# Four graph layers: the flag for the general path formed in the second layer, and no barrier at the end

## The edit

`ck` runs once, for turn 1, in the second layer: the matmul adds into a column of the PSUM bank `adj1` that is not used there, and VectorE copies it to `overi` ahead of the split of `x2`. The block around the fast path and the barrier behind it are gone. Each order is cut in two; between the parts each engine waits for `over_c` and loads `overi`. After its last part each engine branches by itself to `general` or `finish`, TensorE's branch with a hint placed ahead of its last part; the sync engine branches after it has issued both stores and waits for them in `finish`.

```diff
@@ orders of the work (cut)
...
-    c3@0 c2@1 c4@0 c3@1 c4x@1 c4@1 c6@0 c6@1 ck@0"""
+    kw:... b1@1 kw:7@0 b2x@1 ck@1 b2@1 kw:8@0 ... ax:1@1 ax:2@1"""
+TENSOR_LAST = """
+    c3@0 c2@1 c4@0 c3@1 c4x@1 c4@1 c6@0 c6@1"""
...
-    n0q@1 rt:0@1 b1e@1 n1q@1 rt:1@1 e2:0@1 e2:1@1 o2e@0 c2e@0 o2e@1 y2e@0 c2e@1 n2q@0 rt:2@0 y2e@1 n2q@1 rt:2@1
-    n3q@0 rt:3@0 n3q@1 rt:3@1"""
+    n0q@1 rt:0@1 b1e@1 n1q@1 rt:1@1 e2:0@1 e2:1@1 o2e@0"""
+SCALAR_LAST = """
+    c2e@0 o2e@1 y2e@0 c2e@1 n2q@0 rt:2@0 y2e@1 n2q@1 rt:2@1 n3q@0 rt:3@0 n3q@1 rt:3@1"""
...
-    r1@0 r2@0 tr:1-0-10@1 so:0-18@0 nx:0@1 so:18-36@0 nx:1@1 r1@1 so:36-42@0 r2@1 so:42-66@0 so:0-24@1 wg:0@0
-    wg:1@0 so:24-30@1 wg:2@0 so:30-66@1 wg:0@1 wg:1@1 wg:2@1 nx:2@0 nx:2@1 ep@0 nx:3@0 ep@1 nx:3@1 ck@0"""
+    r1@0 r2@0 tr:1-0-10@1 so:0-18@0 nx:0@1 so:18-36@0 nx:1@1 ck@1 r1@1 so:36-42@0 r2@1 so:42-66@0 so:0-24@1 wg:0@0
+    wg:1@0 so:24-30@1 wg:2@0 so:30-66@1 wg:0@1 wg:1@1 wg:2@1"""
+VECTOR_LAST = """
+    nx:2@0 nx:2@1 ep@0 nx:3@0 ep@1 nx:3@1"""
@@ -327,6 +331,11 @@
         xo = each("xo", [128, G, D])
 
         steps, ends = plan_sort()
+        far = {}
+
+        def near_end(engine):
+
+            far[engine] = engine.mark_branch_hint_location()
 
 
         C = G * D
@@ -435,7 +444,7 @@
 
         noted = dict(g0=count_fill("g0", 2 * G, "slot0"), g2=count_fill("g2", 2 * PAIRS, "slot2"),
                      wr=count_fill("w", len(WFILLS), "weighed"))
-        run(TENSOR_ORDER, {n: noted.get(n, lambda t, *which: None) for n, _, _ in parse(TENSOR_ORDER)})
+        run(TENSOR_ORDER + TENSOR_LAST, {n: noted.get(n, lambda t, *which: None) for n, _, _ in parse(TENSOR_ORDER + TENSOR_LAST)})
 
 
         def store(sp, t):
@@ -454,9 +463,6 @@
             sp.dma_start(rowsel[0:64, :], sel_rows).then_inc(rowsel_in, 16)
             sp.dma_start(table[0:32, :, :, :].rearrange("p k a d -> p (k a d)"), tables).then_inc(table_in, 16)
             sp.dma_start(own_loop[:, :], adj_diag).then_inc(loops_in, 16)
-            for n in range(TURNS):
-                store(sp, Turn(n))
-            sp.wait_ge(stored, 16 * TURNS)
 
 
         def tensor_steps(pe):
@@ -774,6 +780,8 @@
             def c4x(t):
 
                 pe.wait_ge(s["x2"], given(t))
+                if t.n == TURNS - 1:
+                    pe.wait_ge(over_c, 1)
                 spread_bias(PA[t.b][:, 0:C], 3, G)
                 add(PA[t.b][:, 0:C], ident, flat(x2[t.b][:, :, :]))
 
@@ -805,8 +813,8 @@
             def ck(t):
 
                 pe.wait_ge(over_a, 1)
-                pe.wait_ge(s["xo"], given(t))
-                new(PQ[t.b][0:1, 0:1], excess[:, 3:4], ones_f).then_inc(over_b, 1)
+                pe.wait_ge(s["x1"], given(t))
+                add(PA[t.b][0:1, 511:512], excess[:, 3:4], ones_f).then_inc(over_b, 1)
 
             def general0(t):
 
@@ -1071,8 +1079,6 @@
             act.dma_start(constb[:, :], consts_b).then_inc(constb_in, 16)
             act.dma_start(biases_less[:, :], biases).then_inc(bias_in, 16)
             act.dma_start(wpre[:, :], w_pre).then_inc(w_pre_in, 16)
-            run(SCALAR_ORDER, scalar_steps(act))
-
 
         def gpsimd_steps(pool):
             V = nc.gpsimd
@@ -1525,7 +1531,7 @@
             def ck(t):
 
                 dve.wait_ge(over_b, 1)
-                V.tensor_copy(overi[0:1, :], PQ[t.b][0:1, 0:1]).then_inc(over_c, 1)
+                V.tensor_copy(overi[0:1, :], PA[t.b][0:1, 511:512]).then_inc(over_c, 1)
 
             def restart():
                 dve.wait_ge(s["chain_dve"], count[0])
@@ -1600,31 +1606,37 @@
                         me=me, we=we, tr=tr, za=za, zb=zb, ep=ep, nx=nx, r1=r1, r2=r2, so=so, wg=wg,
                         z2=z2_, z3=z3_, ck=ck, general0=general0, general2=general2)
 
-        with nc.Block() as block:
-            @block.sync
-            def _(sp):
-                sync_fast(sp)
-
-            @block.vector
-            def _(dve):
-                run(VECTOR_ORDER, vector_steps(dve))
-
-            @block.tensor
-            def _(pe):
-                run(TENSOR_ORDER, tensor_steps(pe))
-
-            @block.scalar
-            def _(act):
-                scalar_fast(act)
-
-            @block.gpsimd
-            def _(pool):
-                run(GPSIMD_ORDER, gpsimd_steps(pool))
-
-
-
+        pe_part, act_part = tensor_steps(nc.tensor), scalar_steps(nc.scalar)
+        pool_part, dve_part = gpsimd_steps(nc.gpsimd), vector_steps(nc.vector)
+        sync_fast(nc.sync)
+        scalar_fast(nc.scalar)
+        run(VECTOR_ORDER, dve_part)
+        run(TENSOR_ORDER, pe_part)
+        run(SCALAR_ORDER, act_part)
+        run(GPSIMD_ORDER, pool_part)
+
+
+
+        for engine in (nc.sync, nc.scalar, nc.gpsimd, nc.vector, nc.tensor):
+            engine.wait_ge(over_c, 1)
         any_over = nc.values_load(overi[0:1, 0:1], min_val=0, max_val=8192)
-        with nc.If(any_over > 0):
+
+        run(VECTOR_LAST, dve_part)
+        near_end(nc.tensor)
+        run(TENSOR_LAST, pe_part)
+        run(SCALAR_LAST, act_part)
+        for n in range(TURNS):
+            store(nc.sync, Turn(n))
+
+        for engine in (nc.sync, nc.scalar, nc.gpsimd, nc.vector):
+            engine.br_cond(any_over < 1, "finish", "general")
+        nc.tensor.br_cond(any_over < 1, "finish", "general").branch_hint(far[nc.tensor])
+        with nc.body("general"):
+            with nc.Block() as block:
+                @block.sync
+                def _(sp):
+                    sp.wait_ge(stored, 16 * TURNS)
+
             for n in range(TURNS, 2 * TURNS):
                 t = Turn(n)
                 with nc.Block() as block:
@@ -1649,6 +1661,9 @@
                     def _(dve):
                         dve.sem_clear(s["chain_dve"])
                         general(vector_steps(dve), GENERAL["vector"], t)
+            nc.br("finish")
+        nc.switch_bb("finish")
+        nc.sync.wait_ge(stored, 16 * TURNS)
 
 
 GENERAL = {
```

More of the change, by code:

```diff
@@ L175 @@
     g0:1-1@0 cr@0 lv@1 g0:2-0@0 ptr@0 g0:2-1@0 wp@0 so1@1 mt@0 g0:3-0@0 g0:3-1@0 ya:0@0 ymx:0@0 g0:0-0@1 ya:1@0
[L176 to L181, removed]
-    c3@0 c2@1 c4@0 c3@1 c4x@1 c4@1 c6@0 c6@1 ck@0"""
+    yb:0@0 ymx:1@0 g0:0-1@1 mt@1 yb:1@0 va@1 g0:1-0@1 g0:1-1@1 ya:0@1 rk2@1 g0:2-0@1 g0:2-1@1 b1@0 so2@1 b2x@0 b2@0
+    g0:3-0@1 cr@1 ya:1@1 ptr@1 g0:3-1@1 c4x@0 ymx:0@1 g2:0@0 yb:0@1 ymx:1@1 g2:1@0 yb:1@1 yc:0@1 kw:0@0 kw:1@0
+    yc:1@1 kw:2@0 kw:3@0 kw:4@0 kw:5@0 kw:6@0 b1@1 kw:7@0 b2x@1 ck@1 b2@1 kw:8@0 kw:9@0 kw:10@0 kw:11@0 kw:12@0
+    kw:13@0 kw:14@0 kw:15@0 g2:0@1 g2:1@1 kw:16@0 kw:17@0 kw:18@0 kw:19@0 kw:0@1 kw:1@1 kw:2@1 kw:3@1 kw:4@1 kw:5@1
+    kw:6@1 kw:7@1 wr:0@0 wr:1@0 kw:8@1 kw:9@1 kw:10@1 wr:2@0 wr:0@1 b3@0 kw:11@1 kw:12@1 ax:0@0 kw:13@1 b3@1 ax:1@0
+    kw:14@1 kw:15@1 ax:2@0 kw:16@1 kw:17@1 kw:18@1 kw:19@1 wr:1@1 c2@0 wr:2@1 ax:0@1 ax:1@1 ax:2@1"""
+TENSOR_LAST = """
+    c3@0 c2@1 c4@0 c3@1 c4x@1 c4@1 c6@0 c6@1"""
 SCALAR_ORDER = """
```

## What the kernel has to compute

```python
def reference(x, adj, nodemask, ...):
    x = _layernorm(x + _L0_gnn_ref(x, adj, L0_gnn_W_pre, L0_gnn_b_pre, L0_gnn_W_post, L0_gnn_b_post), axis=-1)
    x = _layernorm(x + _L1_gnn_ref(x, adj, L1_gnn_weight, L1_gnn_bias), axis=-1)
    x = _layernorm(x + _L2_gnn_ref(x, adj, nodemask, L2_gnn_W1, L2_gnn_b1, L2_gnn_W2, L2_gnn_b2), axis=-1)
    x = _layernorm(x + _L3_gnn_ref(x, adj), axis=-1)
    return x

# L0: messages x_i W + x_j W + b over neighbours; mean, max, min and std of them, scaled three ways, times W_post
# L1: adj @ (x @ weight) + bias
def _L2_gnn_ref(x, adj, mask, W1, b1, W2, b2):
    adj_d = _dilate_adj(adj, mask)                        # drops every k-th neighbour of crowded nodes
    agg = _weighted_nanquantile_agg(x, adj_d > 0)         # sort over the neighbours, three quantiles
    out = (1.0 + EPS_GIN) * x + agg
    h = jax.nn.relu(jnp.einsum('bnc,ch->bnh', out, W1) + b1)
    y = jnp.einsum('bnh,ho->bno', h, W2) + b2
    return y * mask[..., None].astype(dtp)

def _L3_gnn_ref(nodes, edges):
    A = edges + jnp.eye(N, dtype=edges.dtype)
    num = jnp.einsum('bij,bjd->bid', A, nodes)
    denom = jnp.sum(A, axis=2, keepdims=True)
    return num / denom                                    # nan replaced by 0
```

## The kernel as it stood

| | before |
|---|---|
| time, median of 3 runs | 108.56 us (107.8 to 109.12) |
| the profiled execution's own time | 109.3 us |
| its span on the slowest core (core 0) | 107.6 us |
| spans of the 8 cores | 103.7 to 107.6 us |
| busy: TensorE / VectorE / ScalarE / GpSimd | 85% / 68% / 45% / 27% |
| last busy compute instruction (`overi`) | starts at 101.14 us, 0.14 us long |
| `out_dram<-xo`, issue to landing, median of 2 | 2.2 us |

### One profiled run, no edit

One profiled execution on the slowest core, in us unless ns is written; L12 is line 12 of the kernel. 1 busy time (PEld: TensorE's weight loads), 2 busy tenths in 40 slices (PEclk: granted clock), 3 DMA queues, 4 the chain that ended last, 5 costly groups with the idle time before them and its releaser, 6 DMA issues.

```text
span 107.6 us, 2006 instructions; the slowest of 8 cores (103.7 to 107.6 us)
## 1 busy us (share of the span) xinstructions
PE 91.3 (85%) x620; PEld 61.9 (58%) x620; DVE 73.7 (68%) x333; ACT 48.2 (45%) x164; POOL 29.0 (27%) x77
## 2 busy tenths in 40 slices
PE   6584954999999999999999999999999999994000
PEld 2142722964678977668668464454565689984000
DVE  5727559896869994877608998999999990025300
ACT  2320571458996788875574432330000121656200
POOL 5681788772578400000295000000000000000000
PEclk9999996559999999999999999999999999999555
DMA  2978800000000000000000000000000000000110
GB/s 37 210 167 272 272 17 0 9 3 0 0 0 0 3 0 6 0 3 0 0 6 0 0 0 0 0 0 0 0 9 0 0 0 6 0 0 0 64 37 15
DMA packets 2021, 3.06 MB, mean 28 GB/s; under 512 B 499, under 2 KB 1398, under 8 KB 2006
## 3 DMA queue, kind: packets, MB, share of 16 engines
q1 hardware_dynamic: 1712, 2.57, 8.8%
q10 hardware_dynamic: 294, 0.32, 1.2%
HBM read 2.62 MB, written 0.26 MB: 27 GB/s over the span
## 4 chain that ended last, share of the span: by engine, by line
PE 68%; DMA 10%; DVE 8%; SPq 3%; ACT 3%; issue 1%; DVEq 0%
PE pna L467 20%; PE ring L464 15%; DMA adjR<-adj_rows_dram 10%; PE rest L464 9%; PE adj L464 6%; PE adj L467 5%; PE rest L467 4%; PE ring L467 4%; PE pna L464 3%; DVE hot L1501 3%; ACT sq L974 2%; DVE slot L1501 1%; DVE drop L1348 1%; DVE drop L1345 1%; PE pna L591 1%
## 5 line engine op out<-in xcount | busy, mean ns | idle before, releaser
L467 PE MATMUL pna<-constb 128*128 128x512 bf16 x80 | 18.9, 379 | 0.0
L467 PEld LDWEIGHTS pna<-constb 128*128 128x128 bf16 x80 | 7.6, 100 | 8.0 <-issue 0.5
L1501 DVE TENSOR_TENSOR hot<-slot 128x32 f32<-128x32 f32 (+5 forms) x34 | 9.0, 299 | 3.8 <-ACT slot L1013 3.8
L464 PE MATMUL ring<-hot,parts 128*128 128x512 bf16 (+1 forms) x48 | 11.5, 350 | 0.0
L1409 DVE TENSOR_TENSOR slot<-slot 128x32 f32<-128x32 f32 (+5 forms) x36 | 8.5, 287 | 0.8 <-ACT slot L950 0.4
L1465 DVE RECIPROCAL st<-st 128x4 f32<-128x4 f32 x8 | 1.4, 177 | 11.1 <-ACT st L1044 11.1
L950 ACT ACTIVATE slot<-ring 128x512 f32<-128x512 f32 (+1 forms) x16 | 7.8, 517 | 1.7 <-PE ring L464 1.5
L1501 DVE TENSOR_TENSOR slot<-slot 128x32 f32<-128x32 f32 (+5 forms) x34 | 8.4, 275 | 0.0
L1008 ACT ACTIVATE x2T<-rest 128x256 f32<-128x256 f32 x2 | 0.8, 385 | 15.5 <-PE rest L464 15.5
L467 PE MATMUL ring<-all_zero 128*128 128x512 bf16 x14 | 6.7, 629 | 1.0 <-DVE all_zero L1291 1.0
L1170 POOL TENSOR_TENSOR adjD<-constf,rows 128x512 f32<-128x512 f32 x2 | 2.1, 1041 | 16.9 <-DVEq L1435 16.9
(11 more groups left out here) (244 smaller groups left out, 230.3 us busy)
## 6 DMA issues: line engine op xcount, KB each, us to landing
adjT<-adj_cols_dram SPq DMA_DIRECT2D x2, 256.0 KB, 5.6
adjR<-adj_rows_dram SPq DMA_DIRECT2D x1, 512.0 KB, 11.0
weights<-w_rest_dram SPq DMA_DIRECT2D x1, 480.5 KB, 9.1
xT<-x_t_dram SPq DMA_DIRECT2D x2, 128.0 KB, 5.9
out_dram<-xo SPq DMA_DIRECT2D x2, 128.0 KB, 2.2
constb<-consts_b_dram ACTq DMA_DIRECT2D x1, 176.5 KB, 4.3
rowsel<-sel_rows_dram SPq DMA_DIRECT2D x1, 169.0 KB, 10.8
table<-tables_dram SPq DMA_DIRECT2D x1, 160.0 KB, 9.1
```

The costliest lines, as they stand in the source:

```text
L464: return nc.tensor.matmul(*a, start=False, stop=True, skip_group_check=True, **k)
L467: return nc.tensor.matmul(*a, start=True, stop=True, skip_group_check=True, **k)
L1501: mark(("sort", t.n, k), V.tensor_tensor(low if is_min else wire(t, b, 1 - sb_, width), low, high, ALU.min if is_min else ALU.max))
```

## Measured

Faster: a run takes 3.8% less time than it did.

| | before | after |
|---|---|---|
| time, median | 108.92 us (107.8 to 110.18, 5 runs) | 104.34 us (104.28 to 104.84, 5 runs) |
| the profiled execution's own time | 109.3 us | 104.84 us |
| its span on the slowest core | 107.6 us | 103.1 us |
| spans of the 8 cores | 103.7 to 107.6 us | 100.6 to 103.1 us |
| end of the last write of `xo` to end of span, 8 cores | 6.35 to 6.70 us, mean 6.53 | 2.14 to 2.36 us, mean 2.23 |

The new kernel is faster. The ratio is 0.9616, with a 95% interval of 0.9557 to 0.9676; in a second set beside the kernel before it was 0.9611 (0.9508 to 0.9713). Ratios and intervals are of undisturbed executions only, while the medians given are of all runs of a set.

A forecast was written before the change was run, and what follows sets the result against it. The prediction took the kernel's end to be bound by turn 1's last layer norm, a serial chain before the second store; -1.6 -1.3 +0.15 +0.6 = -2.15 us gave 106.4 us, range 104.4 to 108.4 us.

The forecast's parts named there:

- the last layer norm and the second store are a serial chain: Kernel's end, turn 1: VectorE writes `xo` from 100.80 to 101.22 us, then the second store goes out, taking about 2.2 us.
- all behind the landing is what the change acts on: From the second store reaching memory, near 103.4 us, to the span's end at 107.6 us: 4.2 us open to the change.
- the stretch from the landing to the end of the first code transfer, 1.6 us, falls away: Barrier, flag load and branch after the second store reaches memory, through the code transfer at about 104.6 to 105.0 us: -1.6 us.
- of the 2.6 us behind it half stays: After the code transfer at about 104.6 to 105.0 us: about half goes, -1.3 us; part must be the program's own end.
- the early flag costs 0.15 us: Second layer: the flag's matmul (0.19 us) and copy (0.14 us) move there, charged +0.15 us.
- the load on TensorE costs 0.6 us: Flag load at about 90.4 us, between two gapless pieces of work; bounded by 1.2 us, charged +0.6 us.
- The way in which it could have come out slower: Load drains TensorE, code fetched badly, end cost fixed: 1.5 to 2 us added, about 110 us; slower by over 1%: 0.11.

## Afterwards

### Why the prediction was right in its direction and too small in its size

The main cause of the gain: in the kernel before, all five engines jumped over the general path only after the last store had landed, and what such a far jump costs stood in the open. TensorE's branch took 3.58 to 3.88 us there, 3.6 of the 4.6 us between the landing (103.0 us) and the end of the span (107.6 us) on the slowest core. The new kernel took 104.34 us, and 104.83 us in a second set. With only the branches put back behind the landing, by a barrier, it took 107.44 us, and 107.94 us when TensorE's branch had no hint either. With the code to be jumped over removed from the first of these two it took 104.89 us, so it is the distance of the jump that costs, and neither barrier nor branch as such. At the very end a barrier alone lengthens the end by 0.6 us, and so do a load of the flag and the sync engine's register instructions behind the landing.

That the far jump costs because its code has to be fetched is borne out by the code transfers: 40 KB behind the landing on every core with the far target and TensorE's hint, 0 or 16 KB with the near one. Not shown is what TensorE's branch without a hint does in the 2.6 us that follow the first of these transfers.

The steps, in order:

- That the last layer norm and the second store are a serial chain and that all behind the landing is what the change acts on: right. The landing was put at 103.4 us, from the median of both stores (2.2 us; the first took 2.6 and the second 1.7 us); the sync engine's own records put it at 103.0 us, so the piece was 4.6 and not 4.2 us.
- That the stretch from the landing to the end of the first code transfer, 1.6 us, falls away: right in kind.
- That of the 2.6 us behind it half stays, as the program's own end: this step failed. It was mis-sized at 1.3 us; all of it went. It was not an end of the program but the rest of TensorE's branch, which ran from 104.0 to 107.6 us. A view of the source line of the branch would have shown its duration of 3598 ns; the profile's busy times leave branches out. From the last write of `xo`, the output, to the end of the span it was 6.53 us in the mean of the cores and is 2.23 us, 4.3 us less.
- That the early flag costs 0.15 us: mis-sized, it is 0.31 us. The flag's matmul stands in the chain through the second layer, from the write of `x1` to that of `x2` (4.06 to 4.38 us); the copy is free. With the flag alone moved, the kernel before took 109.11 us against 108.42 us.
- That the load on TensorE costs 0.6 us, as it falls between two pieces with no gap: wrong, it costs nothing. The load takes 487 ns, but in the sequencer's queue, which ran about 1.7 us ahead of the array there (load at 88.3 us, the first matmul behind it at 89.99 us). From the write of `x2` to the last `xo` both kernels take 35.22 us on the slowest core.
- One cost was not foreseen: jumps while the store is under way. The sync engine's wait for the landing grew from 1.4 us to 1.6 to 1.9 us. With its load and jump put behind that wait the wait was 1.3 to 1.6 us, but then the other engines' code came later as well. So whether its own jump or the code among the store's data costs the 0.3 us isn't shown.

The sum as the runs have it is -4.6 (barrier, load, branch) +0.3 (landing) +0.31 (flag) +0 (load on TensorE) = -4.0 us; measured by the ratio it is 108.92 x (1 - 0.9616) = 4.2 us, with an interval of 3.5 to 4.8 us. The prediction had -2.15 us and 106.4 us. Its misses did not cancel: too little was taken off and too much put on. So the direction was right for the reason given, while the size was half of what was measured, and the median of 104.34 us lies at the very edge of the stated range of 104.4 to 108.4 us, 0.06 us below it. The way in which it could have come out slower, a load that drains TensorE and an end that is fixed, did not take place.

The hint's share isn't settled. Without it the new kernel took 105.3 us beside 108.37 us, and when measured again 106.98 us beside 108.65 us (two executions). It kept 3.3 us of the gain by the ratio in the first set and 1.7 us in the second; with the hint the gain was 4.2 us.

### What to carry to other kernels

A branch at the end of a kernel over code that is long and not run costs its fetch, and behind the last store nothing hides it: take the decision early, let each engine branch while the store is under way, give TensorE's branch its hint (without it 0.9 to 2.5 us of the 4.2 us were lost here), and leave only the wait for the store behind it. Put the loads of a flag where the sequencer is ahead of its engine; there TensorE's load of 487 ns was free. When a profile shows an empty stretch, ask for the records of the branches and loads in it before dividing it up by guess, and compare the execution's time with its span, since the last fetch may lie behind the last record.

### What the runs showed of the hardware that was not expected

- A branch with a far target took TensorE's sequencer 3.4 to 4.0 us without a hint and 0.38 to 0.48 us with one placed some 9 us ahead (hint at 88.8 us, branch at 97.6 us), and, with the hint, 0.25 us to a near target. On the other engines the far branch is recorded with 45 to 72 ns. With all branches behind a barrier and the hint on TensorE's, the execution's time was 4.86 us above the recorded span, instead of 1.7 us in the kernels before and after. The page "Advanced Engine Details and Errata" of the Trainium skill, section "Control Flow Timing", gives about 108 ns for a compare-and-branch; the records here are 33 to 72 ns on the other engines and 0.25 us and more on TensorE.
- Loads of one word of SBUF into a register took 462 to 550 ns on each of the five engines, early or late.
- A 128 KB store landed 1.7 to 1.9 us after its issue when no engine jumped meanwhile (the kernel whose jumped-over code was removed), 2.0 to 2.7 us in the new kernel, and up to 3.7 us in the new kernel without the hint. Jumps are not the only thing that moves it: the first stores of the kernel before, with no jump near them, took 1.7 to 2.6 us.
- In the new kernel without the hint the stores that took 2.9 to 3.7 us were those of three cores on which a code transfer of 16 KB came at most 1.27 us after the end of the last write of `xo`; on the other five it came 1.31 to 1.64 us after it, and they took 2.1 to 2.3 us.
